# A decoder layer on one core: the mask of self attention's maxima added in VectorE's reduction, p@v in fewer bursts, small steps on GpSimd

## What was changed

Pass 1 of self attention no longer multiplies the mask in. VectorE reads scores and mask in one instruction that computes the negated sum, writes it back over the scores and takes the minimum into `row_max`, so the maxima arrive negated; for cross attention the plain reduction negates. The split of the maxima in high and low part moves to GpSimd, into columns at 96 and above of a 128-column tile. The layernorm takes mean and variance with `bn_stats` and `bn_aggr` on VectorE, and GpSimd makes the power, centres and scales the rows, and adds the bias `bo` to self attention's rows ahead of their store. The p@v tiles are done two at a time: in self attention at 4 of the 16 steps (before 8), in cross attention at 8 (before 14). Output projection and the turn of the last group's maxima come one step earlier. The last layernorm subtracts and scales in one instruction for each 128 rows.

```diff
-        mask_qk = sb("mask_qk", [P, P], BF16)
+        mask_qk = sb("mask_qk", [P, NQT, P], BF16)
...
-        neg_max = sb("neg_max", [P, NQT, SELN], BF16)
+        neg_max = sb("neg_max", [P, NQT, P], BF16)
...
         def values_step(k, t):
 
-            per = k.nkt // 2
+            if k.masked:
+                return (t // G - 1, range(k.nkt)) if t % G == 1 else (None, ())
             if t < 2:
-                return -1, range(t * per, t * per + per)
-            c = t % G - (1 if k.masked else 0)
-            if t < G or not 0 <= c < k.nkt:
-                return None, ()
-            return t // G - 1, (c,)
+                return -1, range(2 * t, 2 * t + 2)
+            return (t // G - 1, range(t % G - 1, t % G + 1)) if t >= G and t % 2 else (None, ())
...
+            def split_max(x, g):
+
+                s = sems[x.kind.name]
+                heads = slice(G * g, G * g + G)
+                high = slice(SEL0 + G * g, SEL0 + G * g + G)
+                low = slice(SEL0 + H + G * g, SEL0 + H + G * g + G)
+                pool.wait_ge(s.s1_read, x.b * x.kind.nb1 + (g + 1) * G * len(x.kind.banks))
+                if x.kind is CROSS and x.first and g == 0:
+                    pool.wait_ge(sems["self"].max_turned, B * NG)
+                after(pool, s.max_turned, x.b * NG + g)
+                nc.gpsimd.tensor_copy(neg_max[:, :, high], row_max[:, :, heads]).then_inc(s.max_high, 1)
+                pool.wait_ge(s.max_high, x.b * NG + (g + 1))
+                nc.gpsimd.tensor_tensor(neg_max[:, :, low], row_max[:, :, heads],
+                                        neg_max[:, :, high], ALU.subtract).then_inc(s.max_ready, 1)
+
+            def norm_rows(x):
+                s, f = sems[x.kind.name], x.b
+                pool.wait_ge(s.var_ready, f + 1)
+                nc.gpsimd.tensor_scalar(ln_neg_mean[:].unsqueeze(2), ln_mv[:, :, 0:1], -1.0, 0.0, ALU.mult, ALU.add)
+                nc.gpsimd.tensor_scalar(ln_var[:, 0:NQT].unsqueeze(2), ln_mv[:, :, 1:2], EPS, 1.0, ALU.add, ALU.mult)\
+                    .then_inc(s.rstd_step, 1)
+                pool.wait_ge(s.rstd_step, 2 * f + 1)
+                nc.gpsimd.tensor_tensor(ln_rstd[:, 0:NQT], ln_var[:, 0:NQT], neg_half[:, 0:NQT], ALU.pow)\
+                    .then_inc(s.rstd_step, 1)
+                pool.wait_ge(s.rstd_step, 2 * f + 2)
+
+                if x.kind.masked:
+                    after(pool, s.x_turned, f)
                     after(pool, s.qc_stored, 16 * f)
-
-                pool.wait_ge(s.var_ready, f + 1)
-                nc.gpsimd.tensor_tensor(ln_rstd[:, 0:NQT], ln_var[:, 0:NQT], neg_half[:, 0:NQT], ALU.pow)\
-                    .then_inc(s.rstd_ready, 1)
+                else:
+                    after(pool, s.x_stored, 16 * f)
+                for j in range(NQT):
+                    last = nc.gpsimd.tensor_scalar(x_new[:, j], ln_sum[:, j], ln_neg_mean[:, j:j + 1], ln_rstd[:, j:j + 1],
+                                                   ALU.add, ALU.mult)
+                last.then_inc(s.x_ready, 1)
...
+            def store_rows(x):
+                s, f = sems[x.kind.name], x.b
+                rows = (x1_d if x.kind.masked else x2_d).rearrange("(b n p) d -> b p n d", b=B, p=P)
                 pool.wait_ge(s.x_ready, f + 1)
-                pool.dma_start(rows[f], x_new[:]).then_inc(s.x_stored, 16)
-                if k.masked:
-
-                    pool.wait_ge(s.qc_ready, f + 2)
-                    nc.gpsimd.tensor_tensor(qc_rest[:], qc[:], qc_parts[:, 0], ALU.subtract).then_inc(s.qc_step, 1)
-                    pool.wait_ge(s.qc_step, f * 2 + 1)
-                    nc.gpsimd.tensor_tensor(qc_parts[:, 1], qc_rest[:], zeros[:], ALU.add).then_inc(s.qc_step, 1)
-                    pool.wait_ge(s.qc_step, f * 2 + 2)
-                    nc.gpsimd.tensor_tensor(qc_parts[:, 2], qc_rest[:], qc_parts[:, 1], ALU.subtract).then_inc(s.qc_split, 1)
-                    pool.wait_ge(s.qc_split, f + 1)
-                    pool.dma_start(qc_d[f].rearrange("a p t -> p a t"), qc_parts[:])\
-                        .then_inc(s.qc_stored, 16)
+                if x.kind.masked:
+
+                    after(pool, s.x_stored, 16 * f)
+                    nc.gpsimd.tensor_tensor(x_res[:], x_new[:], bo_row[:].unsqueeze(1).broadcast_to([P, NQT, D]), ALU.add)\
+                        .then_inc(s.res_ready, 1)
+                    pool.wait_ge(s.res_ready, f + 1)
+                pool.dma_start(rows[f], (x_res if x.kind.masked else x_new)[:]).then_inc(s.x_stored, 16)
...
+            def batch(now, fin, nxt):
+                for t in range(H):
+                    x, h = ahead(now, nxt, t)
+                    if x and h % G == G - 1:
+                        split_max(x, h // G)
+                    if fin:
+                        if t == 10:
+                            norm_rows(fin)
+                        elif t == 11:
+                            store_rows(fin)
+                        elif t == 15 and fin.kind.masked:
+                            split_query(fin)
...
-                                              k_stack[0:KMAX, n, h, k0:k0 + keys], start=True, stop=not k.masked)
-                        if k.masked:
-                            mm = nc.tensor.matmul(bank[:, at:at + P], identb[:], mask_qk[:], start=False, stop=True)
...
-                    mm = nc.tensor.matmul(misc[SEL0:P, j * P:(j + 1) * P], neg_max[:, j], identb[:],
+                    mm = nc.tensor.matmul(misc[:, j * P:(j + 1) * P], neg_max[:, j], identb[:],
...
-                elif t == 7 and fin:
+                elif t == 6 and fin:
                     pe.wait_ge(max_put, now.maxima_put(2))
                     turn_att(fin)
-                elif t == 8 and fin:
+                elif t == 7 and fin:
                     pe.wait_ge(s.att_t_ready, fin.b + 1)
                     output(fin)
-                elif t == 10:
+                elif t == 9:
...
-            def mean(x, n, chain):
-
-                chain(nc.vector.tensor_reduce(ln_mean[:, 0:n], x, AX_X, ALU.add))
-                chain.leave(nc.vector.tensor_scalar(ln_mean[:, 0:n], ln_mean[:, 0:n], 1.0 / D, None, ALU.mult))
-
-            def centre(x, n, chain):
+            dve.wait_ge(w_loaded, 16 * N_LATER)
+
+            def gather_stats(stats, x, n, chain):
+
+                for i in range(n):
+                    ins = nc.vector.bn_stats(stats[:, i], x[:, i])
+                chain.leave(ins)
+
+            def mean_and_variance(mv, stats, n, chain, done):
+
                 chain.begin()
-                chain(nc.vector.tensor_tensor(x, x, ln_mean[:, 0:n].unsqueeze(2).broadcast_to([P, n, D]), ALU.subtract))
-                chain.leave(nc.vector.tensor_tensor(ln_sq[:] if n == NQT else y_sq, x, x, ALU.mult))
-
-            def variance(sq, n, chain, done):
-
-                chain.begin()
-                chain(nc.vector.tensor_reduce(ln_var[:, 0:n], sq, AX_X, ALU.add))
-                nc.vector.tensor_scalar(ln_var[:, 0:n], ln_var[:, 0:n], 1.0 / D, EPS, ALU.mult, ALU.add).then_inc(done, 1)
-
-            def scale_rows(dst, x, n):
-
-                return nc.vector.tensor_tensor(dst, x, ln_rstd[:, 0:n].unsqueeze(2).broadcast_to([P, n, D]), ALU.mult)
+                for i in range(n):
+                    ins = nc.vector.bn_aggr(mv[:, i], stats[:, i])
+                ins.then_inc(done, 1)
...
             def reduce_head(x, h):
                 k, s = x.kind, sems[x.kind.name]
+                if h % G == 0:
+                    if not k.masked and x.first:
+                        dve.wait_ge(sems["self"].max_ready, (B - 1) * NG + h // G + 1)
+                    elif not x.first:
+                        dve.wait_ge(s.max_ready, (x.b - 1) * NG + h // G + 1)
                 for i, pieces in enumerate(k.banks):
                     fill = h * len(k.banks) + i
                     dve.wait_ge(s.s1_full, x.b * k.nb1 + (fill + 1))
                     for at, j, _, keys in pieces:
-                        red = nc.vector.tensor_reduce(row_max[:, j, h:h + 1], pass1_bank(x, fill)[:, at:at + keys],
-                                                      AX_X, ALU.max)
+                        if k.masked:
+                            scores = pass1_bank(x, fill)[:, at:at + keys]
+                            red = nc.vector.tensor_tensor_reduce(
+                                out=scores, in0=scores,
+                                in1=mask_qk[:].rearrange("p n k -> p (n k)")[:, 0:keys], scale=-1.0, scalar=-MASKED,
+                                op0=ALU.add, op1=ALU.min, accum_out=row_max[:, j, h:h + 1])
+                        else:
+                            red = nc.vector.tensor_reduce(row_max[:, j, h:h + 1], pass1_bank(x, fill)[:, at:at + keys],
+                                                          AX_X, ALU.max, negate=True)
                     red.then_inc(s.s1_read, 1)
-
-            def negate_max(x, g):
-
-                k, s = x.kind, sems[x.kind.name]
```

(108 more changed lines are left out.)

18 lines of the change are left out of this document (5 added, 13 removed).

## What the kernel has to compute

```python
x = layernorm(x + self_attention(x))          # 256 keys; bias -slope*|k - q|, keys below the query are masked (-inf)
x = layernorm(x + cross_attention(x, ctx))    # 512 keys, no mask; projections with biases, output bias bo
x = layernorm(x + moe_ffn(x))                 # 40 experts, 8 of them identity; top 6 by softmax score + bias, weights * 2.5
# self_attention:  softmax(q k^T / sqrt(8) + bias) v, heads joined, @ W_out
# moe_ffn:         sum over 32 experts of w[t, e] * (silu(x @ Wg.T) * (x @ Wu.T)) @ Wd.T, plus x * weight of the identity experts
# layernorm:       (x - mean) / sqrt(var + 1e-5), no scale and no shift
```

## Baseline

| what | value |
|---|---|
| time, median of 3 runs | 636.49 us (636.34 to 639.57) |
| profiled execution | 638.05 us, its span 636.2 us |
| TensorE busy | 575.3 us (90%) |
| VectorE busy | 495.6 us (78%) |
| ScalarE busy | 373.4 us (59%) |
| GpSimd busy | 73.9 us (12%) |
| 104 to 112 us: DMA engines' busy share | 0.87 |
| 170 to 190 us (self): TensorE, VectorE, ScalarE busy | 17.86, 15.70, 15.31 us of 20 |
| 210 to 220 us (self to cross): TensorE, VectorE busy | 9.08, 9.83 us of 10 |
| 270 to 320 us (cross): TensorE, VectorE, ScalarE busy | 48.32, 44.37, 40.93 us of 50 |
| 500 to 636 us (experts): TensorE, VectorE busy | 125.09, 97.36 us of 136 |
| VectorE, maxima of 128x256 and of 128x128 (L1179) | 421 and 281 ns; the two of one self head back to back 0.61 us |
| VectorE, tensor + tensor of 128x256, one in PSUM (L1208) | 423 ns |
| VectorE, negated maxima (L1189, L1190) | 198 and 168 ns, 64 times each |
| GpSimd, power of 128x2 (L578); subtraction of 128x256 (L585) | 719 ns; 662 ns |

### Profiler output for the unedited kernel

The page is one execution under the profiler, slowest core; times in us unless marked ns, Lnnn a source line. Parts: engine busy times, 40 slices in busy tenths (PEclk is TensorE's granted clock), DMA queues, the critical chain, the costliest instruction groups (busy, mean ns, idle before and its releaser), DMA issues.

```text
span 636.2 us, 11868 instructions
## 1 busy us (share of the span) xinstructions
PE 575.3 (90%) x4417; PEld 316.1 (50%) x4417; DVE 495.6 (78%) x1197; ACT 373.4 (59%) x682; POOL 73.9 (12%) x92
## 2 busy tenths in 40 slices
PE   5976998977999899999999999997999999999993
PEld 4754666655666445444444444454444444444441
DVE  2978677755777998989889898979468777776854
ACT  3643776765777788887888888775342232242220
POOL 1643021121222202000000000000000000000000
PEclk9988999998999999999999999999899999999998
DMA  8988868875433205152332416700441522413510
GB/s 183 212 185 204 237 118 169 180 161 156 125 62 60 60 17 115 36 112 51 88 83 47 104 35 110 147 2 9 143 134 30 190 82 63 165 58 110 143 33 17
DMA packets 45227, 67.44 MB, mean 106 GB/s; under 512 B 6450, under 2 KB 32218, under 8 KB 42458
## 3 DMA queue, kind: packets, MB, share of 16 engines
q1 hardware_dynamic: 42898, 62.55, 41.7%
q0 software_dynamic: 1280, 3.67, 2.1%
q10 hardware_dynamic: 992, 0.46, 0.3%
HBM read 55.39 MB, written 11.27 MB: 105 GB/s over the span
## 4 chain that ended last, share of the span: by engine, by line
PE 56%; DVE 19%; ACT 9%; issue 9%; DMA 5%; POOL 1%; SPq 0%; DVEq 0%; ACTq 0%; POOLq 0%
PE banks L717 12%; PE banks L679 10%; PE banks L698 8%; PE banks L910 5%; PE banks L898 4%; PE banks L913 4%; DVE row_max L1179 4%; ACT q_region L1023 4%; ACT p_region L1012 2%; PE banks L733 2%; DMA qc_d<-qc_parts 2%; DVE kc_region L1388 2%; DMA qks_d<-kc_region 2%; PE banks L743 1%; DVE kc_region L1384 1%
## 5 line engine op out<-in xcount | busy, mean ns | idle before, releaser
L1179 DVE TENSOR_REDUCE row_max<-banks 128x1 f32<-128x512 f32 (+2 forms) x512 | 239.6, 517 | 45.6 <-PE banks L682 31.7
L1012 ACT ACTIVATE p_region<-banks 128x512 f32<-128x512 f32 (+1 forms) x384 | 200.5, 561 | 75.8 <-PE banks L701 39.3
L679 PE MATMUL banks<-kc_region,q_region 96*128 96x512 bf16 x256 | 98.4, 384 | 5.2 <-DVE row_max L1179 4.9
L698 PE MATMUL banks<-q_region,kc_region 128*128 128x256 bf16 x512 | 96.7, 272 | 3.4 <-ACT p_region L1012 3.4
L1079 ACT ACTIVATE kc_region<-banks 128x512 f32<-128x512 f32 x64 | 38.2, 597 | 103.7 <-PE banks L910 103.7
L717 PE MATMUL banks<-p_region,v_cross 128*9 128x256 f32 x1024 | 76.8, 384 | 0.0
L1023 ACT CAST q_region<-banks 32x1024 bf16<-32x1024 f32 x64 | 64.3, 1005 | 14.9 <-PE banks L727 13.2
L1384 DVE TENSOR_TENSOR kc_region<-kc_region,banks 128x512 f32<-128x512 f32 x64 | 44.0, 687 | 36.7 <-PE banks L913 29.7
L679 PE MATMUL banks<-ks_region,q_region 96*128 96x256 bf16 (+1 forms) x256 | 51.8, 256 | 18.3 <-issue 12.3
L698 PEld LDWEIGHTS banks<-q_region,kc_region 128*128 128x128 bf16 x512 | 49.7, 99 | 36.2 <-ACT p_region L1012 6.4
L898 PE MATMUL banks<-kc_region,ks_region 128*128 128x512 f32 x128 | 65.2, 593 | 0.0
(11 more groups left out here) (150 smaller groups left out, 762.2 us busy)
## 6 DMA issues: line engine op xcount, KB each, us to landing
kc_region<-wt_d SPq DMA_DIRECT2D x128, 128.0 KB, 3.0
kc_region<-kc_d SPq DMA_DIRECT2D x24, 384.0 KB
q_region<-qks_d SPq DMA_DIRECT2D x72, 64.0 KB
ks_region<-qks_d SPq DMA_DIRECT2D x24, 192.0 KB
q_region<-qc_d SPq DMA_DIRECT2D x72, 64.0 KB
qks_d<-kc_region SPq DMA_DIRECT2D x16, 192.0 KB, 6.1
kc_d<-prep_region SPq DMA_DIRECT2D x8, 384.0 KB, 8.4
kc_region<-in_k_plain SPq DMA_DIRECT2D x3, 896.0 KB
```

Of the source, the lines that this page charges most:

```text
L679: mm = nc.tensor.matmul(bank[:, at:at + keys], q_stack[0:KMAX, n, h, j * P:(j + 1) * P], k_stack[0:KMAX, n, h, k0:k0 + keys], start=True, ...
L698: mm = nc.tensor.matmul(bank[:, at:at + qs], k_stack[:, n, h, kt * P:(kt + 1) * P], q_stack[:, n, h, 0:qs], start=True, stop=not k.masked)
L1012: nc.scalar.activation(probs[k.name][:, g % 2, h % G, at:at + size], pass2_bank(x, fill)[:, 0:size], ACT.Exp).then_inc(s.p_ready, 1)
L1179: red = nc.vector.tensor_reduce(row_max[:, j, h:h + 1], pass1_bank(x, fill)[:, at:at + keys], AX_X, ALU.max)
```

## A guess before measuring

The prediction took TensorE to set the pace once the loads are through. Its terms, 1 + 6.5 + 1.5 + 8 + 1.5, were summed to 18 us, hence 618.5 us, raised to 620 us for GpSimd; range 608 to 631 us.

## Timing with the edit

Run time went down by 2.6%.

The changed kernel takes 620.96 us (median of 4 runs, 620.2 to 624.08), the kernel before on the same chip 638.03 us (636.34 to 639.78). The ratio is 0.9741, with a 95% interval of 0.9693 to 0.979: the change makes the kernel 2.6% faster. The medians stand 17.1 us apart. The profiled execution of the changed kernel is the longest of its four, 624.08 us, with a span of 622.3 us; the profile before had a span of 636.2 us, so the two traces stand 13.9 us apart.

The account below looks back on a forecast made before the run.

Parts of the forecast that it names:

- the late self batches: Self attention behind the load wait: two mask products a head (1.9 us) and four bursts (0.8 us) saved a batch, 6.5 us.
- cross attention gains by fewer p@v bursts: Cross attention: bursts fall from 14 to 8 a batch at 0.21 us each, 10 us, counted as 8 us.
- The doubt that GpSimd would get in the way of the maxima: Self attention's short steps: GpSimd, 0.72 us for a power, may hold TensorE up; forecast raised from 618.5 to 620 us.
- what is saved before 140 us is waited out: Early self attention: savings before 140 us mostly get added to TensorE's 6.59 us wait for loads; counted as 1 us.
- change-over: From self to cross attention, VectorE 9.83 us busy in 10: the small steps that leave it are worth 1.5 us.
- tail: End of the last layernorm: a serial chain that loses some 1.5 us.
- The way to be slower: Self attention: fused instruction costs twice the reduction's 0.61 us a head, about 643 us in all; slower given 0.07.

## Review

### Why the prediction was right on the time and wrong on its reasons

The forecast was 620 us in 608 to 631 us, faster with a chance of 0.87. The kernel takes 620.96 us where the kernel before takes 638.03 us. The direction, the time and the range hold. Two steps of the sum do not: fewer bursts of the product of probabilities and values (p@v) gave little in cross attention, and the mask and the bursts gave far less than the late self batches were to gain. The layernorm's relief of VectorE, to which the sum gave nothing in either, made up for it, so the close total is in good part luck. The terms also add up to 18.5 us and not to the 18 us of the sum.

**The main cause.** The kernel is faster because most of the layernorm of each attention batch left VectorE. With that part alone put back (mean, centring, squares, variance and scaling on VectorE, all else as changed) the kernel took 633.13 us, 0.9967 of the kernel before, where the full change gives 0.9741. A steady cross batch went from 27.82 us before to 26.53 us, and back to 27.56 us with the layernorm on VectorE. In the trace of that kernel TensorE waits 0.37 and 0.51 us for the maxima's reduction to free a bank, and takes 3.36 us over heads that otherwise take 2.33. VectorE is not the bound over a whole batch (42.86 us busy in 50 there); it is around the layernorm's steps, where four operations, 1.5 us together, stand ahead of one head's reductions of 1.28 us and two more ahead of the next, and the three banks of scores don't cover that. Over eight cross batches 1.03 us each are 8.2 us of the 12 us between 633.13 and 620.96 us. The late self batches lose 0.7 us each, and the stretch from the seventh self batch to the first cross batch 2.7 us (52.3 us in place of 49.6). How much of the rest is scatter stays open: the two traces, of one of this kernel's shortest executions and of the changed kernel's longest, stand only 7.5 us apart. Nor was it separated how much comes from the shorter form of the layernorm and how much from its move to GpSimd.

**Step that failed: cross attention gains by fewer p@v bursts.** The sum had 8 us for cross attention, from 6 bursts fewer a batch at 0.21 us. The stage did give 8.3 us, but not from there. With 14 bursts in place of 8 put back, the changed kernel took 622.34 us and 26.79 us a batch; the double bursts alone, in the kernel before, gave 635.04 us against 637.89 us and 27.67 us a batch. Six bursts less are worth 0.15 to 0.26 us a batch, not 1.26 us: 1.2 to 2.1 us in all. The 0.21 us were read rightly as a wait, and it fell (15.6 to 9.1 us in 150 us), but the wait for ScalarE's bank rose in its place (4.7 to 9.9 us). The error was to take a wait of an engine that is 0.97 busy by the profile for time that the engine would win. The opposite error stood beside it: VectorE's relief, worth 1.03 us a batch, was given no term in cross attention, and the prediction gives no reason for it.

**Step that missed by size: the late self batches.** The sum had 6.5 us for 2.5 batches, 2.7 us each: 1.9 us for the mask products and 0.8 us for four bursts fewer. A batch went from 18.63 to 17.72 us, 0.9 us. The mask products do cost 0.06 us each, but with them back on TensorE the batch takes 18.53 us, so their 1.9 us bring 0.8. Most of the rest is waited for at ScalarE's copy of the maxima, 2.7 us a batch where it is 1.95 us with the mask products. The change puts both p@v tiles, the copy of their outputs and ScalarE's 1.0 us copy of the maxima into one step, and TensorE then stands up to 0.86 us at the next use of that bank. With the tiles spread over two steps again (and a second buffer for the split cross query, which the late batches do not wait for) a batch took 17.3 us, so four fewer bursts here cost 0.4 us in place of saving 0.8. The layernorm, which had no term here either, brings 0.7 us: with it back on VectorE the batch takes 18.41 us.

The doubt that GpSimd would get in the way of the maxima was right, but the reason given, GpSimd's 0.72 us for a power, was not it. The maxima queue behind the wait for a 12 us store: this stopped TensorE for 2.57 us ahead of 109.34 us, after which its granted clock was 0.50 from 110 to 115 us, the lower of its two levels. With the maxima's split back on VectorE TensorE still stopped for 2.35 and 3.10 us, for rows that GpSimd makes behind the same store. The Trainium skill, in "TensorE: Matmul & The Clock Gate", part 1, says that the throttled clock is the default and activity releases it; the trace agrees, with the idle stretch ahead of the 0.50. Yet a stop of 2.67 us, in the kernel with the mask products back, left the clock at 1.00.

**Step that held in kind: what is saved before 140 us is waited out.** With a second buffer for the split query, which takes those stops away, and the p@v tiles over two steps, early batches ran at 17.3 us, TensorE then waited 7.0 us for the loads, and the sums of the fifth self batch came at 157.86 us, where the changed kernel has them at 157.53. The 1 us counted for it, and the 7.5 us for self attention in all, can't be checked by these traces. At the seventh self batch the changed kernel stood 2.3 us ahead in its own trace and 6.6 us ahead in the one with only the cross bursts put back, and the load wait of the kernel before ended at 146.17 us in one trace and at 144.46 us in another with the same self attention.

**Steps that held: change-over and tail.** From the seventh self batch to the first cross batch 2.1 us were won, where the sum had 1.5 and a share of the cross term; with the layernorm back on VectorE they are lost again. The experts and the last layernorm gave 1.2 us against 1.5: after the last sum, the statistics and their merging take 0.87 and 0.38 us where six operations took 3.26 us (628.34 to 631.60 us), and the scaling in four instructions takes 1.11 us where it took 0.69.

**The way to be slower.** The fused instruction was feared at twice the reduction's price. It does not cost that: heads in a row stand 0.58 to 0.63 us apart, where the two reductions of a head took 0.61 us. The Trainium skill, in "VectorE: DVE Perf Modes", section "Two Vector instructions with no wait between them", says that an operation which also writes its accumulator is two instructions; the trace agrees, with a read of the accumulator of 141 ns behind each, which the next instruction overlaps.

### What to carry to other kernels

Busy shares over a stage hide the bound of a few steps: look at what stands between two reductions in the stream of the engine that frees the banks, and compare that stretch with what the banks in hand can cover. A short wait of a busy engine is a gain only if the next buffer is free at that moment; test it by changing the wait alone. An engine that takes over small work takes over its place in the chain too, with everything that it waits for: here the maxima stood behind a DMA wait in GpSimd's stream and stopped TensorE for 2.57 us. And a trace of one execution can mislead where a stretch waits for loads: the same self attention ended 2.3 us ahead in one and 6.6 us in another.

### What the runs showed of the hardware

- A fused add, write-back and minimum over PSUM took 437 ns for 128x256 and 331 ns for 128x128, plus 141 ns to read the accumulator; the plain reduction took 421 and 281 ns. By their starts a head with its mask took 0.6 us all the same, so sums of single means overstate it.
- Statistics of 128x128 took VectorE 282 ns, their merging 166 ns; for two tiles back to back 0.48 and 0.25 us.
- GpSimd took 188 ns for a cast of 128x8, 200 ns for a subtraction of 128x8, 445 ns for adding and multiplying 128x128, and 718 ns for a power of 128x2.
- TensorE's mean granted clock over an execution was 0.971 to 0.985 in the kernel before, 0.964 to 0.974 in the changed kernel and 0.974 to 0.980 with the mask products back. After 2.57 us of idling it was 0.50 for 5 us in one trace; after 2.67 us of idling in another it stayed at 1.00.
- A store of 192 KB from GpSimd's queue took 11 to 12.5 us to land while the DMA engines were 0.60 to 0.98 busy.
